# A cross-attention and feed-forward kernel: two stages in one block, the flag read through TensorE, and keys kept in long rows

## The chip, the cores and the metric

The kernel runs on one core of a Trainium2 chip. The metric is the device time of one execution in microseconds (us). It is taken from several executions, and one more execution was profiled. Engines: PE is TensorE, DVE is VectorE, ACT is ScalarE, POOL is GpSimd, SP is SyncE, which issues the DMAs.

## The reference

```python
x = x + xattn(layernorm(x), ctx, ctx, mask, ...)     # x: 16 x 512 x 512, ctx: 16 x 77 x 512, 16 heads of 32
x = x + ffn(layernorm(x), ...)
# xattn: q = LN(x) @ w_q.T + b_q; k, v from ctx; softmax(q k / sqrt(32), masked) v; @ w_out.T + b_out
# ffn(x): h = LN(x) * gamma + beta
#   y = silu(h @ w1 + b1), z = y @ w2 + b2, returns x + 0.5 z
#   w1 (512 x 2048) and w2 (2048 x 512) are integer codes - 128, times a scale per 128 rows and column
```

All is float32. The kernel keeps that precision by splitting each matmul operand into a high part (the 32-bit type that TensorE reads, fp32r) and a low part (the rest), and by adding three products of parts (high with high, high with low, low with high).

## The kernel before, in words

The work has three stages, and each is a block: all engines meet at its end before the next one begins.

**Stage 1** (`keys_and_values`) splits the weights and the context, and makes keys and values for all 16 sequences. The keys come in 16 tiles of 128 features by 308 keys (n = 0 to 15: four chunks c of four sequences, four feature groups g), of 12 matmuls each (L396). ACT writes the high part of a tile (L325) and DVE the low part (L361) into one of three buffers `k_out`, and SP stores the two parts with one DMA each (L280). The layout in memory is sequence, feature, part, group, key, so one DMA writes rows of 77 numbers, 308 bytes. A buffer is written again when its stores have landed. Eight PSUM banks hold the tiles, and a bank is free when DVE has made the low part. Then come ten tiles of values, of 12 matmuls each (L408): DVE adds the bias (L378), ACT makes the high part (L334), DVE the low part (L372), and SP stores rows of 4096 bytes (L286). Two steps that belong to attention are queued in between, the statistics of the first sequence on DVE (L149) and its normalization on ACT (L177).

**Stage 2** (`attention`) works through 16 sequences b, the middle ones in a loop over pairs. The order is written out by hand for each engine: for each of four head groups g, PE transposes the probabilities of sequence b in three pieces (T, L1033), makes scores and queries of the next one, projects a token tile of the sequence before (O, L1059) and weighs the values (V, L1047). All 512-wide results go through two `work` banks, all transposes through two `tbank` banks, scores through four `score` banks. DVE and ACT empty them: high and low parts of the transposed probabilities `pT` (L745, L865), of the weighed values `aT` (L785, L871), and the residual sum `res` (L909), to which POOL has added the output bias (L628). SP loads `res` from x and stores the sum to `x_kept_dram` (L574, L580). Beside this each sequence converts one of 16 blocks of feed-forward weights, which SP stores to `w_kept_dram` (L540). ACT adds up the magnitudes of the low parts of the codes (L777) and POOL gathers them in `lo_any` (L677); a flag says whether any low part is not zero.

`feed_forward_head` places what the third stage needs early over buffers that attention has finished with. In the last sequence (b = 15) SP loads there the first rows, the constants and the first two weight blocks (`UNDER` = 2), DVE takes the statistics after its last step of g = 3 (L1195 to L1253), POOL makes the scales after two bias additions (L1211 to L1226), and ACT normalizes to `h` (L1235) at the very end. POOL ends the stage with a reduction of `lo_any` over the partitions (`partition_all_reduce`, L713) and a comparison that writes `lo_used` (L715).

**Stage 3** (`feed_forward`). PE begins with 16 transposes of `h` (L1627), from which ACT and POOL make the high and low parts of `hT` (L1461, L1469, L1406). Then it reads `lo_used` into a register and branches:

```python
            start()
            pe.wait_ge(lo_known, 1)
            used = pe.value_load(lo_used[0:1, 0:1], min_val=0, max_val=1)
            with pe.If(used != 0):
                sequences(True)
            with pe.Else():
                sequences(False)
```

The second way leaves out the products with the low part of the codes, which are zero for these inputs. Each sequence has 16 steps f, each with 8 matmuls into four `g_bank` banks (L1654, L1657), from which ACT and DVE build `y` (L1476, L1563), ACT applies SiLU (L1484, L1485) and POOL makes the low part `a` (L1414). Two steps later PE runs 3 matmuls into `s_bank` (L1667) and 6 into three `z_bank` banks (L1682, L1685), which DVE, ACT and POOL add up. SP starts the stage with the loads of the remaining 14 weight blocks (L1183), the second sequence's rows (L1178) and the low parts (L1187). Line 98 is the helper `wait`, line 454 and line 216 are the ends of the blocks of stages 2 and 1.

Of the kernel before, what the change touches and what calls it, by code (L numbers as in the profile page):

```python
# [69 lines left out]
UNDER = 2  # L70
# [135 lines left out]
def keys_and_values(nc, head, ctxT, wT, b_k, b_v, k_dram, v_dram, w_q, w_o, k_diag, v_diag):  # L206
# [7 lines left out]
    NKO = 3  # L214
    NVO = 4
    with ExitStack() as ctx:
# [13 lines left out]
        k_out = [sb(f"k_out{i}", [P, 2, CHUNK], F32R) for i in range(NKO)]  # L230
# [21 lines left out]
        def _(sp):  # L252
# [23 lines left out]
            for n in range(NK):  # L276
                c, g = n // KT, n % KT
                sp.wait_ge(k_lo, n + 1)
                for part in (HI, LO):
                    sp.dma_start(  # L280
                        k_dram[c * CHUNK_B:(c + 1) * CHUNK_B, :, part, g, :].rearrange("b p k -> p b k").bitcast(F32),
                        k_out[n % NKO][:, part, :].rearrange("p (b k) -> p b k", k=KEYS).bitcast(F32),
                    ).then_inc(k_kept[n % NKO], 16)
# [5 lines left out]
            for i in range(NKO):  # L289
                sp.wait_ge(k_kept[i], 32 * len(range(i, NK, NKO)))  # L290
# [10 lines left out]
        def _(act):  # L301
# [18 lines left out]
            for n in range(NK):  # L320
                c, g = n // KT, n % KT
                act.wait_ge(full, n + 1)
                if n >= NKO:
                    act.wait_ge(k_kept[n % NKO], 32 * (n // NKO))
                nc.scalar.activation(k_out[n % NKO][:, HI, :], bank[n % NB][:, 0:CHUNK], ACT.Identity,  # L325
                                     bias=bk[:, g:g + 1]).then_inc(k_hi, 1)
                if n in (4, 8):
                    hi_w(1 + n // 4)
# [8 lines left out]
        def _(dve):  # L337
# [20 lines left out]
            for n in range(NK):  # L358
                g = n % KT
                dve.wait_ge(k_hi, n + 1)  # L360
                nc.vector.scalar_tensor_tensor(  # L361
                    out=k_out[n % NKO][:, LO, :], in0=bank[n % NB][:, 0:CHUNK], scalar=bk[:, g:g + 1],
                    in1=k_out[n % NKO][:, HI, :].bitcast(F32), op0=ALU.add, op1=ALU.subtract).then_inc(k_lo, 1)
# [87 lines left out]
def attention(nc, head, ff_head, x, mask, k_dram, v_dram, x2_dram, w_q, w_o, k_diag, v_diag, ff_weights, w_dram):  # L451


    with ExitStack() as ctx:
        def sb(name, shape, dt=F32):
            return ctx.enter_context(nc.sbuf_tensor(name, shape, dt))

        def sem(name):
            return ctx.enter_context(nc.semaphore(name))

        ident, bq, bo, x_sb = head.ident, head.bq, head.bo, head.x_sb
        bq_done, xn_done = head.bq_done, head.xn_done
        xT = sb("xT", [P, 2, KT, SEQ], F32R)
        qT = sb("qT", [P, 2, 2, SEQ], F32R)
        prob = sb("prob", [P, KT, TT, GK])
        neg_peak = sb("neg_peak", [P, KT, TT * HG])
        total = sb("total", [P, KT, TT * HG])
        inv = sb("inv", [P, KT, TT * HG])
        pT = sb("pT", [P, 2, 2, 3, SEQ], F32R)
        aT = sb("aT", [P, 2, 2, KT, SEQ], F32R)  # L470
        res = sb("res", [P, TT, DM])
        mask_sb = sb("mask_sb", [P, 2, TT, KEYS], I32)
        bias = sb("bias", [P, 2, TT, KEYS])
        q1, q2, s2 = ff_weights
        codes = sb("codes", [P, DW + CODES], I32)
        s2_row = sb("s2_row", [P, DW])
        scaled = sb("scaled", [P, DW])
        made = sb("made", [P, W_ROW], F32R)
        lo_sum = sb("lo_sum", [P, 2])
        minus_zero = sb("minus_zero", [P, 1])  # L480
        lo_any, lo_all, lo_used = ff_head.of_lo
        score = ctx.enter_context(nc.psum_tensor("score", [P, TT, 512], F32))
        work = [ctx.enter_context(nc.psum_tensor(f"work{i}", [P, 512], F32)) for i in range(2)]
        tbank = [ctx.enter_context(nc.psum_tensor(f"tbank{i}", [P, 512], F32)) for i in range(2)]

        mask_in, k_in, v_in = ([sem(f"{n}{i}") for i in range(2)] for n in ("mask_in", "k_in", "v_in"))
        res_in = [sem(f"res_in{t}") for t in range(TT)]
        x2_out = [sem(f"x2_out{t}") for t in range(TT)]
        bias_done, res_ready = sem("bias_done"), sem("res_ready")
        work_full, work_free = sem("work_full"), sem("work_free")  # L490
        t_full, t_hi, t_lo = sem("t_full"), sem("t_hi"), sem("t_lo")
        x_hi, q_hi, a_hi = sem("x_hi"), sem("q_hi"), sem("a_hi")
        score_full, masked, peaked = (sem(n) for n in ("score_full", "masked", "peaked"))
        exp_done, totalled, inverted, normed = (sem(n) for n in ("exp_done", "totalled", "inverted", "normed"))
        codes_in, made_kept, zero_set, any_set = (sem(n) for n in ("codes_in", "made_kept", "zero_set", "any_set"))
        code_f, code_hi, code_lo, lo_summed = (sem(n) for n in ("code_f", "code_hi", "code_lo", "lo_summed"))
# [3 lines left out]

        def run(eng, start, body, end):

            start()
            body(0, 0)
            body(1, 1)
            with eng.Fori(1, BATCH // 2 - 1) as pair:
# [769 lines left out]

# [532 lines left out]
```

## Time and profile before

| | |
|---|---|
| Median of three runs | 2007.03 us (2006.17 to 2008.08) |
| Profiled execution | 2008.7 us |
| Its span, first to last instruction | 2006.7 us |
| Mean granted TensorE clock | 0.982 |
| PE busy | 1891.8 us (94%) |
| DVE busy | 1619.5 us (81%) |
| ACT busy | 1421.6 us (71%) |
| POOL busy | 1208.0 us (60%) |
| DMA packets | 155114, of them 89760 under 512 bytes |

Busy is the time in which an engine had an instruction under way. The profiled execution lasted 2.0 us longer than its span, and is 1.7 us above the median of the runs. The granted clock is a share of the full TensorE clock; 1.00 is 2.4 GHz and 0.50 is 1.2 GHz.

### The profile page before, as it was taken

To read this page: it belongs to the slowest core of one execution; us is meant where nothing else is said; L and a number is where in the kernel's file an instruction comes from. 1 tells how busy PE (TensorE), PEld (TensorE's weight loads), DVE (VectorE), ACT (ScalarE), POOL (GpSimd) and SP (SyncE) were. 2 spreads that over 40 slices of the span, in tenths; PEclk is the share of its full clock that TensorE was granted. 3 is DMA by queue.
4 is the path that set the end of the run, shared out by engine and by line. 5 is a ranking of instruction groups with operands and counts; after the bars stand their busy time and mean duration, and the time that the engine had idled before them with its cause. 6 is when DMAs were issued, how large, how long until landed. Compare 5 with 4: busy or idle time off the path is not lost.

```text
span 2006.7 us, 34117 instructions
## 1 busy us (share of the span) xinstructions
PE 1891.8 (94%) x9080; PEld 1539.7 (77%) x9080; DVE 1619.5 (81%) x2357; ACT 1421.6 (71%) x2952; POOL 1208.0 (60%) x1021
## 2 busy tenths in 40 slices
PE   6678999999999999969999999999999999999998
PEld 6567888887888888756877877777778777777776
DVE  4478888888888888727888888888888888888887
ACT  3267777776777677627778778777777787778775
POOL 1024444444444444436788778777877787778776
PEclk9889999999999999989999999999999999999999
DMA  9723333333444333437101110111011001101100
GB/s 223 183 63 91 112 112 117 111 111 111 123 128 128 113 116 100 134 123 312 42 1 43 43 43 0 42 43 42 1 42 42 22 21 42 43 0 42 43 22 22
DMA packets 155114, 158.32 MB, mean 79 GB/s; under 512 B 89760, under 2 KB 102304, under 8 KB 152944
## 3 DMA queue, kind: packets, MB, share of 16 engines
q1 hardware_dynamic: 154992, 157.07, 26.0%
q14 instruction: 91, 0.75, 0.1%
q8 instruction: 31, 0.51, 0.1%
HBM read 96.61 MB, written 60.42 MB: 78 GB/s over the span
## 4 chain that ended last, share of the span: by engine, by line
PE 50%; ACT 2%; DVE 1%; POOL 1%; issue 1%; DVEq 0%; ACTq 0%; POOLq 0%
PE g_bank L1654 11%; PE g_bank L1657 11%; PE z_bank L1685 8%; PE z_bank L1682 8%; PE s_bank L1667 8%; PE g_bank L1697 1%; PE g_bank L1627 1%; DVE y L1563 1%; POOL a L1414 1%; ACT y L1476 0%; ACT h_f L1461 0%; DVE z_sum L1578 0%; ACT y L1485 0%; POOL hT L1406 0%; ACT a L1484 0%
## 5 line engine op out<-in xcount | busy, mean ns | idle before, releaser
L1563 DVE SCALAR_TENSOR_TENSOR y<-g_bank,s_col,y 128x512 f32<-128x512 f32 x768 | 575.6, 750 | 176.5 <-ACT y L1476 130.8
L1414 POOL TENSOR_TENSOR a<-y,a 128x512 fp32r<-128x512 f32 x256 | 331.9, 1296 | 184.4 <-ACT y L1485 172.7
L1426 POOL TENSOR_TENSOR z_sum<-z_sum,z_part 128x512 f32<-128x512 f32 x320 | 411.8, 1300 | 49.3 <-ACT z_part L1493 47.5
L1654 PE MATMUL g_bank<-hT,w 128*128 128x512 f32 x1024 | 409.3, 400 | 6.8 <-POOL hT L1406 5.7
L1657 PE MATMUL g_bank<-hT,w 128*128 128x512 f32 x1024 | 405.6, 396 | 0.0
L634 POOL TENSOR_TENSOR prob<-prob,inv 128x1232 f32<-128x1232 f32 x64 | 144.1, 2251 | 350.5 <-DVE inv L902 350.5
L1682 PE MATMUL z_bank<-a,w 128*128 128x512 f32 x768 | 312.6, 407 | 0.0
L1493 ACT ACTIVATE z_part<-z_bank,s_col 128x512 f32<-128x512 f32 x320 | 209.6, 686 | 134.3 <-PE z_bank L1685 131.8
L1685 PE MATMUL z_bank<-a,w 128*128 128x512 f32 x768 | 303.7, 395 | 0.0
L1578 DVE SCALAR_TENSOR_TENSOR z_sum<-z_bank,s_col,z_sum 128x512 f32<-128x512 f32 x400 | 283.6, 742 | 3.9 <-PE z_bank L1685 3.7
L755 ACT ACTIVATE prob<-prob,neg_peak 128x77 f32<-128x77 f32 x1024 | 275.1, 356 | 2.2 <-DVE neg_peak L894 2.2
L1654 PEld LDWEIGHTS g_bank<-hT,w 128*128 128x128 f32 x1024 | 192.7, 188 | 67.3 <-issue 8.1
L1667 PE MATMUL s_bank<-a,w 128*128 128x512 f32 x768 | 222.6, 398 | 5.7 <-POOL a L1414 5.7
L1657 PEld LDWEIGHTS g_bank<-hT,w 128*128 128x128 f32 x1024 | 192.7, 188 | 45.0
L1476 ACT ACTIVATE y<-g_bank,b_col,s_col 128x512 f32<-128x512 f32 x256 | 198.1, 774 | 29.1 <-PE g_bank L1657 18.4
L1011 PE MATMUL work<-xT,w_q 128*128 128x512 f32 x768 | 196.6, 405 | 1.4 <-DVE xT L852 1.4
L1059 PE MATMUL work<-w_o,aT 128*128 128x512 f32 x768 | 192.9, 401 | 1.5 <-DVE aT L871 1.5
L1667 PEld LDWEIGHTS s_bank<-a,w 128*128 128x128 f32 x768 | 142.3, 188 | 42.1 <-POOL a L1414 9.1
L1059 PEld LDWEIGHTS work<-w_o,aT 128*128 128x128 f32 x768 | 145.3, 191 | 35.3 <-DVE aT L871 1.9
L1484 ACT ACTIVATE a<-y 128x512 fp32r<-128x512 f32 x256 | 160.3, 626 | 11.2 <-PE z_bank L1685 11.2
L1685 PEld LDWEIGHTS z_bank<-a,w 128*128 128x128 f32 x768 | 144.7, 188 | 30.1
L1682 PEld LDWEIGHTS z_bank<-a,w 128*128 128x128 f32 x768 | 144.4, 188 | 30.5 <-DVE z_sum L1578 0.2
(105 smaller groups left out, 3040.9 us busy)
## 6 DMA issues: line engine op xcount, KB each, us to landing
x_sb<-in_x SPq DMA_DIRECT2D x16, 1024.0 KB, 5.9
res<-in_x SPq DMA_DIRECT2D x64, 256.0 KB, 3.6
w_kept_dram<-made SPq DMA_DIRECT2D x16, 1024.0 KB, 5.1
x_kept_dram<-res SPq DMA_DIRECT2D x64, 256.0 KB, 2.0
x<-x_kept_dram SPq DMA_DIRECT2D x16, 1024.0 KB, 5.1
out_x<-x SPq DMA_DIRECT2D x64, 256.0 KB, 2.3
w<-w_kept_dram SPq DMA_DIRECT2D x16, 576.0 KB, 13.1
codes<-in_fc_q SPq DMA_DIRECT2D x32, 256.0 KB, 5.4
```

The lines of the kernel that those rows point to most:

```text
L755: ins = nc.scalar.activation(tile, tile, ACT.Exp, scale=1.0, bias=neg_peak[:, g, t * HG + j:t * HG + j + 1])
L1059: mm = nc.tensor.matmul(to[:, :], aT[:, par, s, g, t * P:(t + 1) * P], w_o[:, m, g, :], start=(i == 0 and g == 0), stop=(i == 2 and g == K ...
L1414: nc.gpsimd.tensor_tensor(a[:, f % 2, LO, :], y[:, f % 2, :], a[:, f % 2, HI, :].bitcast(F32), ALU.subtract).then_inc(a_lo, 1)
L1426: nc.gpsimd.tensor_tensor(z_sum[:, c + 1, :], z_sum[:, c + 1, :], z_part[part_of(f, c)][:, :], ALU.add).then_inc(z_added, 1)
L1493: nc.scalar.activation(z_part[part_of(f, c)][:, :], z_bank[c][:, :], ACT.Copy, scale=s2_col[:, c, f:f + 1]).then_inc(z_scaled, 1)
L1563: nc.vector.scalar_tensor_tensor(out=y[:, f % 2, :], in0=g_bank[k][:, :], scalar=s1_col[:, k, f:f + 1], in1=y[:, f % 2, :], op0=ALU.mult, ...
L1578: nc.vector.scalar_tensor_tensor(out=z_sum[:, c + 1, :], in0=z_bank[c][:, :], scalar=s2_col[:, c, f:f + 1], in1=z_sum[:, c + 1, :], op0=AL ...
L1654: nc.tensor.matmul(g_bank[k][:, :], w[f][:, hi], hT[par][:, HI, k, :], start=True, stop=False)
L1657: nc.tensor.matmul(g_bank[k][:, :], w[f][:, hi], hT[par][:, LO, k, :], start=False, stop=True).then_inc(g_full, 1)
L1667: mm = nc.tensor.matmul(s_bank[:, :], w[f][:, (W2_HI, W2_LO)[s]], a[:, f % 2, m, :], start=(f == 0 and i == 0), stop=(f == NF - 1 and i == 2))
L1682: nc.tensor.matmul(z_bank[c][:, :], w[f][:, hi], a[:, f % 2, HI, :], start=True, stop=False)
L1685: nc.tensor.matmul(z_bank[c][:, :], w[f][:, hi], a[:, f % 2, LO, :], start=False, stop=True).then_inc(z_full, 1)
```

## The change

**Keys.** `k_out` holds a whole chunk (four sequences, both parts, four groups), there are two such buffers, and SP stores a chunk with one DMA once its four tiles are there. A row in memory is now 2464 bytes long.

**One block.** Attention and feed-forward hand out their programs for each engine, and one block runs the one after the other. The feed-forward banks are attention's own (`g_bank` is `score`, `s_bank` and `z_bank` are the `work` and `tbank` banks), and its buffers lie so that `hT0`, `h_f` and a third weight block (`UNDER` = 3) are over buffers that are free before attention's last steps. The steps around the seam are in a new order. DVE takes the first feed-forward statistics after g = 2 of the last sequence, ACT normalizes in g = 3 ahead of its high part of the weighed values, and POOL makes the scales with no bias addition ahead of them. PE transposes `h` before the last sequence's four projections. SP loads the third weight block when the values are weighed; it loads the other 13 once attention's last stores have landed.

**Flag.** PE transposes the column `lo_any` into one row of a `tbank` bank, DVE takes its maximum and compares it. The reduction on POOL is gone.

```diff
-    NKO = 3
+    NKO = 2
-        k_out = [sb(f"k_out{i}", [P, 2, CHUNK], F32R) for i in range(NKO)]
+        k_out = [sb(f"k_out{i}", [P, CHUNK_B, 2, KT, KEYS], F32R) for i in range(NKO)]
...
+            for c in range(NC):
+                sp.wait_ge(k_lo, c * KT + KT)
+                sp.dma_start(
+                    k_dram[c * CHUNK_B:(c + 1) * CHUNK_B].rearrange("b p t g k -> p b (t g k)").bitcast(F32),
+                    k_out[c % NKO][:, :, :, :, :].rearrange("p b t g k -> p b (t g k)").bitcast(F32),
+                ).then_inc(k_kept[c % NKO], 16)
...
-                if n >= NKO:
-                    act.wait_ge(k_kept[n % NKO], 32 * (n // NKO))
+                if g == 0 and c >= NKO:
+                    act.wait_ge(k_kept[c % NKO], 16 * (c // NKO))
...
@@ attention, SP, end @@
             for t in range(TT):
                 load_res(LAST, t)
+            sp.wait_ge(work_full, ordinal("V3", LAST) + 1)
+            ff_head.load_w(sp, UNDER - 1)
             keep_made(LAST)
...
@@ attention, POOL, end @@
-            for t in range(2):
-                add_bo(LAST, t)
             ff_head.on_gpsimd(pool)
             lo_scaled(LAST)
-            for t in range(2, TT):
-                add_bo(LAST, t)
             gather_lo(LAST, 1)
-            pool.wait_ge(any_lo, NF + 1)
-            nc.gpsimd.partition_all_reduce(lo_all[:, :], lo_any[:, :], P, RMAX).then_inc(all_lo, 1)
-            pool.wait_ge(all_lo, 1)
-            nc.gpsimd.tensor_scalar(lo_used[:, :], lo_all[:, :], 0.0, None,
-                                    ALU.is_gt).then_inc(ff_head.lo_known, 1)
...
@@ attention, ACT, body, g == 3, ahead of a_his(b, par, 2) @@
+                    if isinstance(b, int) and b == LAST:
+                        ff_head.on_scalar(act)
...
@@ attention, DVE @@
+        def read_flag():
+            dve.wait_ge(lo_turned, 1)
+            nc.vector.tensor_reduce(lo_all[0:1, :], tbank[0][0:1, 0:P], AX.X, ALU.max).then_inc(all_lo, 1)
+            dve.wait_ge(all_lo, 1)
+            nc.vector.tensor_scalar(lo_used[0:1, :], lo_all[0:1, :], 0.0, None,
+                                    ALU.is_gt).then_inc(ff_head.lo_known, 1)
...
-                    if g == 3 and isinstance(b, int) and b == LAST:
+                    if g == 2 and isinstance(b, int) and b == LAST:
                         ff_head.on_vector(dve)
...
             for t in range(TT):
+                if t == 2:
+                    read_flag()
                 project(LAST, t)
...
@@ attention, PE @@
+    def turn_flag(pe):
+        pe.wait_ge(any_lo, NF + 1)
+        pe.wait_ge(t_lo, tiles)
+        nc.tensor.transpose(tbank[0][0:1, 0:P], lo_any[:, 0:1], ident[:, :]).then_inc(lo_turned, 1)
+
+    def banks_drained(pe):
+        pe.wait_ge(work_free, works)
+        pe.wait_ge(t_lo, tiles)
...
+    g_bank, s_bank, z_bank = attn.score, attn.work[0], [attn.work[1]] + attn.tbank
...
@@ feed-forward, PE, fc2_scaled @@
+                if f == 0 and first(b):
+                    attn.banks_drained(pe)
...
+        block = whole.enter_context(nc.Block())
...
+        @block.gpsimd
+        def _(pool):
+            attn.on_gpsimd(pool)
+            for t in range(2):
+                attn.add_last_bo(pool, t)
+            for k in range(KT):
+                ffn.first_lo(pool, k)
+                if k < 2:
+                    attn.add_last_bo(pool, 2 + k)
+            ffn.on_gpsimd(pool)
...
+        @block.tensor
+        def _(pe):
+            attn.on_tensor(pe)
+            ffn.turn_first(pe)
+            for t in range(TT):
+                attn.project_last(pe, t)
+                if t == 0:
+                    attn.turn_flag(pe)
+            ffn.on_tensor(pe)
```

## Rows read from the trace of the kernel before

**Rows 1.** Page, part 1: busy us, share of the span, instructions.
```profile
PE 1891.8 (94%) x9080; PEld 1539.7 (77%) x9080; DVE 1619.5 (81%) x2357; ACT 1421.6 (71%) x2952; POOL 1208.0 (60%) x1021
```

**Rows 2.** Timeline of PE, stage 1: start us, us, operation, idle before it and releaser.
```profile
10.07 20.45 PE L396 MATMUL kv_bank<-ctx_split,w_k 128*128 128x308 f32 x132 [10.07 <-DVE w_k L341]
...
59.44 17.13 PE L408 MATMUL kv_bank<-w_v,ctx_split 128*128 128x512 f32 x72 [1.06 <-DVE k_out L361]
89.65 1.94 PE L999 MATMUL tbank<-ident,x_sb 128*128 128x128 f32 x8 [13.09 <-PEq L216]
```

**Rows 3.** Timeline of PE from the last sequence to the feed-forward's transposes.
```profile
859.45 0.64 PE L1033 MATMUL tbank<-ident,prob 128*102 128x128 f32 x4 [1.96 <-DVE pT L865]
859.85 4.58 PE L1059 MATMUL work<-w_o,aT 128*128 128x512 f32 x12
...
872.91 11.37 PE L1059 MATMUL work<-w_o,aT 128*128 128x512 f32 x48 [1.50 <-DVE aT L871]
897.87 3.42 PE L1627 MATMUL g_bank<-ident,h 128*128 128x128 f32 x16 [13.59 <-PEq L454]
```

**Rows 4.** Timeline of PE, the feed-forward's start.
```profile
906.96 0.77 PE L1654 MATMUL g_bank<-hT,w 128*128 128x512 f32 x1 [5.66 <-POOL hT L1406]
...
916.22 0.96 PE L1667 MATMUL s_bank<-a,w 128*128 128x512 f32 x3 [0.61 <-POOL a L1414]
```

**Rows 5.** Waits, 0 to 130 us: total us, times, longest.
```profile
ACT k_out L325 <- DMA k_kept_dram<-k_out: 33.1, 13, 12.2
```

**Rows 6.** DMA issues, 0 to 92 us: count, size of one, median us to landing.
```profile
k_kept_dram<-k_out SPq DMA_DIRECT2D x32, 154.0 KB, 5.9
v_kept_dram<-v_out SPq DMA_DIRECT2D x9, 512.0 KB, 2.7
```

**Rows 7.** The tile k_kept_dram, 0 to 92 us: ns min/median/max, first and last start.
```profile
L280 SPq DMA_DIRECT2D k_kept_dram<-k_out x32: 372/508/3317, 21.5 to 68.0; - x32
```

**Rows 8.** Page, part 6: DMA issues, KB each, median us to landing.
```profile
w_kept_dram<-made SPq DMA_DIRECT2D x16, 1024.0 KB, 5.1
x_kept_dram<-res SPq DMA_DIRECT2D x64, 256.0 KB, 2.0
```

**Rows 9.** Timeline of DVE, the last operation of stage 1.
```profile
84.15 0.69 DVE L372 TENSOR_TENSOR v_out<-w_raw,v_out 80x512 fp32r<-80x512 f32 x1 [0.28 <-ACT v_out L334]
```

**Rows 10.** Timeline of DVE, last sequence: the last step of g = 2, and the statistics.
```profile
857.29 0.69 DVE L871 TENSOR_TENSOR aT<-work,aT 128x512 fp32r<-128x512 f32 x1 [2.02 <-ACT aT L785]
858.71 1.29 DVE L865 TENSOR_TENSOR pT<-tbank,pT 103x512 fp32r<-103x512 f32 x2 [0.73 <-ACT pT L745]
...
867.82 0.69 DVE L1195 BATCH_NORM_STATS2 stats<-x 128x6 f32<-128x512 f32 x1
...
870.72 0.18 DVE L1253 TENSOR_SCALAR s_col<-s_col 128x48 f32<-128x48 f32 x1
```

**Rows 11.** Timeline of POOL, the end of stage 2.
```profile
874.76 2.54 POOL L628 TENSOR_TENSOR res<-res,bo_row 128x512 f32<-128x512 f32 x2 [14.35 <-DMA res<-in_x]
...
889.59 0.38 POOL L713 PARTITION_ALL_REDUCE lo_all<-lo_any  x1 [5.90 <-issue]
897.11 0.26 POOL L715 TENSOR_SCALAR lo_used<-lo_all 128x1 int32<-128x1 f32 x1 [7.14 <-issue]
```

**Rows 12.** Sequencer rows by source line: duration ns min/median/max, first and last start.
```profile
L454 PEldq DRAIN  x1: 4357/4357/4357, 880.0 to 880.0; - x1
L1745 PEldq TENSOR_LOAD <-lo_used x1: 489/489/489, 897.9 to 897.9; - x1
L1746 PEldq COMPARE_BRANCH  x1: 7902/7902/7902, 898.8 to 898.8; - x1
L1731 PEldq COMPARE_BRANCH  x6: 83/215/223, 1172.3 to 1855.2; - x6
```

**Rows 13.** Windows: busy us of each engine, granted clock, DMA share, GB/s.
```profile
905.00:907.00 2.00, 0.04 (x1) 0.07 (x1) 0.00 (x0) 0.00 (x0) 0.99 (x1) 0.50 1.05 415
```

**Rows 14.** The tile w, 820 to 915 us: all loads of weight blocks.
```profile
DMA to landing us min/median/max: 4.4/14.6/17.8
```

More of the change, by code:

```diff
@@ L67 @@
 LAST = BATCH - 1
-UNDER = 2
+UNDER = 3
 class AttentionHead:
@@ L1154, in feed_forward_head @@
     h = place("h", [P, TT, DM])
-    w = []
-    for f in range(NF):
-        w.append(place(f"w{f}", [P, W_ROW], F32R))
-        assert f >= UNDER or at[0] <= base + free
+    w = [place(f"w{f}", [P, W_ROW], F32R) for f in range(UNDER - 1)]
+    assert at[0] <= base + free
+    hT0, h_f = place("hT0", [P, 2, KT, SEQ], F32R), place("h_f", [P, 2, SEQ])
+    w.append(place(f"w{UNDER - 1}", [P, W_ROW], F32R))
+    assert at[0] <= base + free_late
+    w += [place(f"w{f}", [P, W_ROW], F32R) for f in range(UNDER, NF)]
     const_in, halved = sem("const_in3"), sem("halved")
@@ L1243, in on_sync @@
             sp.dma_start(to[:, :, :], of).then_inc(const_in, 16)
-        for f in range(UNDER):
+        for f in range(UNDER - 1):
             load_w(sp, f)
@@ L1771, in xattn_ffn @@
-        feed_forward(nc, ff_head, out)
+        free_late = free + 4 * (2 * 3 * 2 * KT * P)
+        ff_head = feed_forward_head(nc, whole, free, free_late, x2_dram, w_dram, ident, gamma, beta, s1, b1,
+                                    s2_col, b2_col)
+        w_q = whole.enter_context(nc.sbuf_tensor("w_q", [P, 2, KT, DM], F32R))
+        k_diag = whole.enter_context(nc.sbuf_tensor("k_diag", [P, 2, 2 * KT, GK], F32R))
+        x_sb = whole.enter_context(nc.sbuf_tensor("x_sb", [P, TT, DM], F32))
@@ new lines, in xattn_ffn, with _ @@
+        ffn = feed_forward(nc, whole, ff_head, attn, out)
+        block = whole.enter_context(nc.Block())
+        @block.sync
+        def _(sp):
+            attn.on_sync(sp)
+            ffn.on_sync(sp)
+        @block.gpsimd
[3 more added lines that the diff above has]
+                attn.add_last_bo(pool, t)
+            for k in range(KT):
+                ffn.first_lo(pool, k)
+                if k < 2:
+                    attn.add_last_bo(pool, 2 + k)
+            ffn.on_gpsimd(pool)
@@ L1774, with _ @@
+        @block.scalar
+        def _(act):
+            attn.on_scalar(act)
+            ffn.on_scalar(act)
+        @block.vector
+        def _(dve):
+            attn.on_vector(dve)
+            ffn.on_vector(dve)
+        @block.tensor
+        def _(pe):
+            attn.on_tensor(pe)
+            ffn.turn_first(pe)
+            for t in range(TT):
+                attn.project_last(pe, t)
+                if t == 0:
+                    attn.turn_flag(pe)
+            ffn.on_tensor(pe)
 def kernel(x, ctx_1024, mask_Bx1xSxS2_ik0, L0_xattn_w_q, L0_xattn_b_q, L0_xattn_w_k, L0_xattn_b_k, L0_xattn_w_v,
```

1905 lines of the change are left out of this document (943 added, 962 removed).

## The prediction

> **What bounds the kernel now.** I read the page first: PE is busy for 94% of the span [rows 1]. A change that keeps all matmuls can therefore gain only where PE stands still. The waits and the timeline of PE show three such places: 13.09 us before attention's first transpose [rows 2], 13.59 us before the feed-forward's first transpose [rows 3], and 5.66 us before its first product [rows 4]. The change works at exactly these. The two steady stages keep their instructions and their order, and I cost them at nothing: PE covers them, as it did before.
>
> **Stage 1, the keys.** ACT waited 33.1 us, 13 times, for key stores to land [rows 5]. There are 32 of them, of 154 KB each [rows 6]; SP issued them from 21.5 to 68.0 us, one per 1.5 us [rows 7]. The stores, not PE, set the pace: PE did key and value matmuls from 10.07 us with gaps and had nothing from 76.56 us, which is 89.65 less 13.09 [rows 2]. Without the waits PE needs 192 key matmuls at 20.45/132 = 0.155 us and 120 value matmuls at 17.13/72 = 0.238 us [rows 2], together 58.3 us. It would end at 10.07 + 58.3 = 68.4 us.
>
> Is it free of waits with the new stores? A chunk is 1232 KB in one DMA. The rows bound its landing: at the pace of the value stores, 2.7 us for 512 KB in rows of 4096 bytes, it is 6.5 us, and at the pace of the block stores, 5.1 us for 1024 KB, 6.1 us [rows 6, 8]; at the bytes per time of the short rows it is 8 stores' worth, 8 × 1.5 = 12 us. I take 6, since 2464 bytes are nearer to 4096 than to 308. The first chunk's store goes out near 23 us behind loads; with the longest wait of before, 12.2 us [rows 5], it lands by 35, and the second by 38. That holds ACT at most until 35 for the third chunk and until 38 for the fourth. PE has eight banks, so it is not stopped: its value tile r needs the low part of key tile 8 + r, and it gets to the first at 39.8 us. DVE and ACT need about 1.4 us for a value tile against PE's 2.86, so they may begin as late as 50 us and still be level at the end.
>
> After PE's last product come the bias addition, the high part and the low part, some 2.3 us with DVE's 0.69 for one [rows 9], so DVE ends at 70.7. From DVE's end to PE's first transpose it was 89.65 − 84.84 = 4.81 us, for the last value store and the meeting of the engines [rows 2, 9], and that stays. Attention starts at 75.5 instead of 89.65: **−14.1 us**.
>
> **The seam, moved steps.** DVE's first feed-forward statistics last from 867.82 to 870.90, 3.1 us. They now follow the end of 857.29's operation at 857.98, and the low parts of `pT` behind them, which began at 858.71, begin at 861.0 [rows 10]. PE's third piece waited for exactly those [rows 3], so PE loses **2.3 us** and so does what follows. (The 12 matmuls behind took 4.58 us and not 2.84, at a low clock [rows 3]; a longer standstill before them may add up to 1.1 more, and I take 0.) If ACT and POOL find room for their steps in the same stretch, as POOL's 14.35 us of idling before its bias addition suggests [rows 11], the normalization is there at 868, before PE wants it. Its 16 transposes took 3.42 us at a low clock [rows 3]; at full clock I take 1.9. They stand between the last weighing and the first projection, where PE waited 1.50 us for `aT` anyway [rows 3], so they cost 0.4. The projections start at 872.91 + 2.7 = 875.6 and, at the old 11.37 us, end at 887.0. POOL's two bias additions and four low parts interleave at 1.3 us each [rows 11] from 875.8, when the residual rows land: the last low part is there at 886. SP's wait for three stored blocks and not two was met long before; the third block's load goes out near 875.5, behind the residual loads and ahead of the stores, far from its use, and delays none of them by more than its issue. The flag's one transpose and DVE's two small operations I put at 0.6 us on DVE, between two projections 2.8 us apart; nothing waits for them but the flag. The wait for drained banks is met by then.
>
> **The seam, what goes.** POOL's reduction kept the block open until 897.37 [rows 11], and with the barrier and the transposes PE stood or idled through 884.28 to 906.96 but for 3.42 us. What is late next is the register and the branch. The branch took 7.90 us on PE's sequencer, from 898.8 to 906.7, while the DMA engines were full (415 GB/s) [rows 12, 13]; the 5.66 us put down to POOL [rows 4] are this. The sequencer, however, runs ahead of the array: its drain began at 880.0 and waited 4.36 us for the last matmuls [rows 12]. Shifted by 2.7 it reaches the flag at 882.7, the flag is there at about the same time, load and registers take 0.9, and the branch begins at 883.6, with 3.4 us of matmuls still queued. Its price is bounded by a loop's branch, 0.08 to 0.22 us, and 7.90 us [rows 12]. The DMA engines are nearly idle at that moment (only stores of 256 KB, 2.0 us each [rows 8]), so I take 3 us, near a lone transfer: it is hidden, and the array goes from the last projection to the first product at 887.0. That is **−20.0 us**.
>
> The Trainium skill, "Runtime: NRT & Kernel Launch", section "Instruction fetch mechanics", says that a taken branch whose target lies outside the prefetched pages stalls until a DMA has brought the page. By that rule the merged block does not remove the stall, it only moves it; the row of 7.90 us agrees that there is one. Were all of it exposed, the seam would give 4.5 us less.
>
> From the first product to the first `s_bank` product it was 9.26 us [rows 4], begun at half clock, 1.2 GHz [rows 13]. The array now comes warm out of 11 us of projections. Eight to sixteen matmuls at 0.2 us less each would be 1.6 to 3.2; the rest is the chain of ACT, DVE and POOL, which no clock shortens. Below, nothing. I take **−1.6**. From there PE is continuous in both kernels.
>
> One new limit: SP loads the fourth block when the last store has landed, at 888.2 + 2.5, and it lands 4.4 us later, the shortest of its kind [rows 14], at 895.1. PE wants it after the first `s_bank` group, at 894.6 + 2.2 = 896.8. This cushion is under 2 us. I cost it at nothing, with 5 us as its upper end.
>
> **Sum.** −14.1 − 20.0 − 1.6 = −35.7 us against the profiled 2008.7 us: 1973.0. The median of the runs is 1.7 lower, so 1971.3.
>
> **The rivals.**
> A, the forecast: 1971.3, chance 0.6.
> B, the branch is exposed. The same 7.90 us from 883.6 end at 891.5: 4.5 us more, 1975.8. For it: the only such branch in the trace. Against: the full DMA engines beside it. Chance 0.15. This is also what the rule of "Instruction fetch mechanics" would give if the fetch is as long on quiet engines.
> C, the weights run dry: the fourth block, or the fifth behind 1024 KB of rows, comes up to 5 us late: 1976. Chance 0.1.
> D, the key stores cost by the byte and not by the row: four of 12 us end where 32 ended, stage 1 gains nothing, 1985.4. For it: the first stores already queued behind loads. Against: the block stores of 1024 KB, with long rows, landed at twice the bytes per time [rows 7, 8]. Chance 0.12. This is also the case in which half the change doesn't do what it says.
> E, slower. The buffers and banks lie elsewhere; if that makes POOL's and ACT's accesses collide, each feed-forward step grows; it is (1855.2 − 1172.3)/160 = 4.27 us, from five passes of a loop over two sequences of 16 steps [rows 12]. The whole gain is spent when 256 steps grow by 0.14 us, and at 0.2 us the time is 2022. Nothing in the rows speaks for it. Chance 0.03.
>
> **The numbers.** A measurement here tells from no change what is over 0.2%, 4 us. A to D are faster by more, 0.97; E gives slower 0.02 and same 0.01. The range takes in A, B and C with the bounds of A: 3.2 instead of 1.6 in the ramp and a warmer start of attention give 1967; C on top of a stage 1 that gains only 8 of its 14 us gives 1982. D and E, 0.15, are outside.
>
> **What would show it.** Right: 4 key stores and no waits of ACT over 7 us in all after 34 us; PE without a gap from 10 to 68 us; attention at 75 to 76; 16 transposes of `h` before the last 48 projection matmuls; no idle of PE over 1 us between the last projection and the first product; a clock of 1.00 there. Wrong: a branch row that ends after the array has run dry (B), a wait of L1654 for w (C), waits of ACT for key stores of 12 us (D), a step over 4.3 us (E).

## The result, and the profile after

The changed kernel takes 1991.51 us (median of 4 runs, 1988.14 to 1994.11), the kernel before took 2007.55 us beside it (4 runs, 2006.17 to 2008.23). The ratio is 0.9924, with a 95% interval from 0.9912 to 0.9937. That is 16 us faster, where 36 were forecast, and outside the range of 1967 to 1982. The profiled execution took 1993.69 us.

Page, parts 1 and 3, of the changed kernel: busy us, share of the span, instructions; queue: packets, MB.

```profile
span 1991.6 us, 34066 instructions
PE 1876.8 (94%) x9081; PEld 1541.2 (77%) x9081; DVE 1617.9 (81%) x2359; ACT 1425.1 (72%) x2952; POOL 1206.3 (61%) x1019
...
q14 instruction: 112, 0.91, 0.2%
```

PE is busy for 15.0 us less than in [rows 1], although it does the same matmuls and one transpose more. And the queue that fetches instructions moved 112 packets; it was 91 before. Both were to matter.

**Stage 1** went as forecast. Timeline of PE, changed kernel, as in [rows 2]:

```profile
10.36 30.05 PE L396 MATMUL kv_bank<-ctx_split,w_k 128*128 128x308 f32 x192 [10.36 <-DVE w_k L340]
40.25 27.94 PE L408 MATMUL kv_bank<-w_v,ctx_split 128*128 128x512 f32 x120
74.25 1.94 PE L1037 MATMUL tbank<-ident,x_sb 128*128 128x128 f32 x8 [6.06 <-PEq L216]
```

All 192 key and 120 value matmuls now stand in two rows without a gap, and attention begins at 74.25 and not 89.65. DMA issues and a wait of ACT in the same stretch, against [rows 5, 6]:

```profile
k_kept_dram<-k_out SPq DMA_DIRECT2D x4, 1232.0 KB, 6.1
```

```profile
ACT k_out L323 <- DMA k_kept_dram<-k_out: 5.0, 1, 5.0
```

A chunk of 1232 KB lands in 6.1 us (6 were taken), and ACT waits once, 5.0 us.

**The seam** went as forecast too. Timeline of PE, changed kernel, against [rows 3, 4]:

```profile
884.75 1.09 PE L1071 MATMUL tbank<-ident,prob 128*102 128x128 f32 x4 [4.14 <-DVE pT L866]
885.50 5.07 PE L1004 MATMUL work<-w_o,aT 128*128 128x512 f32 x12
...
897.37 1.91 PE L1638 MATMUL score<-ident,h 128*128 128x128 f32 x16
899.04 3.02 PE L1004 MATMUL work<-w_o,aT 128*128 128x512 f32 x12
901.90 0.27 PE L1012 MATMUL tbank<-ident,lo_any 128*1 128x128 f32 x1
901.92 8.61 PE L1004 MATMUL work<-w_o,aT 128*128 128x512 f32 x36
911.06 0.47 PE L1672 MATMUL score<-hT,w 128*128 128x512 f32 x1 [0.53 <-issue]
...
918.38 0.96 PE L1687 MATMUL work<-a,w 128*128 128x512 f32 x3
```

The wait in front of the third piece grew from 1.96 to 4.14 us: the statistics. The 13.59 and 5.66 us of standing are gone; 0.53 us is left, and that is the branch. PE's sequencer, against [rows 12]:

```profile
L1760 PEldq COMPARE_BRANCH  x1: 3807/3807/3807, 907.1 to 907.1; - x1
```

It ends at 910.9, and the array's last projection ended at 910.53.

**The two steady stages** did not stay as they were. The branch at the end of each loop gives the length of a pass. PE's sequencer in the loops of attention and of the feed-forward, kernel before (the second is in [rows 12]) and changed kernel:

```profile
L506 PEldq COMPARE_BRANCH  x6: 83/218/234, 311.6 to 785.3; - x6
```

```profile
L517 PEldq COMPARE_BRANCH  x6: 83/218/234, 296.3 to 808.6; - x6
L1746 PEldq COMPARE_BRANCH  x6: 83/215/223, 1171.0 to 1842.9; - x6
```

A pass of attention (two sequences) took (785.3 − 311.6)/5 = 94.7 us and takes (808.6 − 296.3)/5 = 102.5. A pass of the feed-forward took (1855.2 − 1172.3)/5 = 136.6 and takes (1842.9 − 1171.0)/5 = 134.4. In us, from PE's starts in both traces:

| stretch | before | after | difference | forecast |
|---|---|---|---|---|
| start to attention's first transpose | 89.65 | 74.25 | −15.4 | −14.1 |
| to the last V-product's end | 781.8 | 823.3 | +41.5 | +2.3 |
| to the first feed-forward product | 35.5 | 13.5 | −22.0 | −22.3 |
| to the first `s_bank` product | 9.3 | 7.3 | −1.9 | −1.6 |
| to the end | 1090.4 | 1073.3 | −17.2 | 0 |
| sum | 2006.7 | 1991.6 | −15.0 | −35.7 |

(The forecast's −20.0 for the seam had the statistics' 2.3 us set off against it.) So two things were to be found: what costs attention's loop 7.8 us a pass, and what gives the feed-forward 17 us.

**The lead in attention.** The waits of ACT in 250 to 850 us, changed kernel:

```profile
ACT pT L746 <- issue: 40.6, 10, 5.3
```

The kernel before has no such row. "issue" is time in which the engine waited for nothing that the profile shows. The timeline of ACT shows where, around the jump back at 298.7 us:

```profile
298.63 0.60 ACT L786 ACTIVATE aT<-work 128x512 fp32r<-128x512 f32 x1 [1.49 <-PE work L1085]
299.12 0.30 ACT L771 ACTIVATE made<-scaled 128x128 fp32r<-128x128 f32 x1
302.30 0.60 ACT L746 ACTIVATE pT<-tbank 103x512 fp32r<-103x512 f32 x1 [2.87 <-issue]
307.55 0.60 ACT L746 ACTIVATE pT<-tbank 103x512 fp32r<-103x512 f32 x1 [4.66 <-issue]
```

ACT stands twice, ahead of the loop's first instruction and again four instructions later (the sequencer's own steps among them are left out of these rows), and so in each of the passes after the first. In the kernel before the two activations of L745 stand in one row there, 314.67 to 315.75 us, with no idling. In both kernels a pass is 278 records of ACT in the trace, the sequencer's included; what differs is where it begins: 325 records stand ahead of it before, and 314 after. The eleven are waits. ACT waited for key stores at 13 tiles and waits at 2 now, and a second semaphore costs an instruction of its own. What ACT stands for shows in the queue that fetches instructions. DMA queues in 320 to 780 us, the middle of the loop, changed kernel (packets, MB):

```profile
q14 instruction: 21, 0.17, 0.1%
```

The kernel before fetched nothing there, in nearly five passes; 21 packets is also the difference between 91 and 112. In the first of the halts above one of them starts at 300.6 us, and in the second one at 305.3.

The Trainium skill, "Runtime: NRT & Kernel Launch", section "Instruction fetch mechanics", says that an engine's instruction memory is refilled in blocks of 256 instructions, that most engines hold two, and that a jump outside the held blocks waits for a fetch. By that a loop of 278 instructions covers two blocks or three, depending on where it begins. The trace agrees in that the same loop fetches from one place and not from the other; the size of a block no run here measured.

### The profile page after: what moved, and what is told of

Read it like the earlier page. It is cut to its first block, busy times and chain, and to the rows that moved or that the text cites. A ratio compares the mean times of both kernels' runs of the same rounds, so it can differ in the third digit from the quotient of the medians.

```text
span 1991.6 us, 34066 instructions
## 1 busy us (share of the span) xinstructions
PE 1876.8 (94%) x9081; PEld 1541.2 (77%) x9081; DVE 1617.9 (81%) x2359; ACT 1425.1 (72%) x2952; POOL 1206.3 (61%) x1019
## 4 chain that ended last, share of the span: by engine, by line
PE 72%; DVE 11%; issue 6%; ACT 6%; POOL 1%; ACTq 0%; DVEq 0%; POOLq 0%
PE score L1672 11%; PE score L1675 10%; PE work L1049 8%; PE work L1687 8%; PE work L1004 6%; PE work L1085 6%; PE tbank L1702 5%; PE tbank L1705 5%; PE work L1705 3%; PE tbank L1071 3%; PE work L1702 3%; DVE y L1576 2%; ACT prob L756 2%; DVE total L901 2%; DVE pT L866 2%
## 5 line engine op out<-in xcount | busy, mean ns | idle before, releaser
L1576 DVE SCALAR_TENSOR_TENSOR y<-score,s_col,y 128x512 f32<-128x512 f32 x768 | 575.6, 750 | 136.3 <-ACT y L1490 95.7
L1672 PE MATMUL score<-hT,w 128*128 128x512 f32 x1024 | 404.6, 395 | 2.5 <-issue 0.5
L1675 PE MATMUL score<-hT,w 128*128 128x512 f32 x1024 | 399.5, 390 | 0.0
L1507 ACT ACTIVATE z_part<-tbank,s_col 128x512 f32<-128x512 f32 x320 | 209.8, 687 | 117.1 <-PE tbank L1705 108.5
L1672 PEld LDWEIGHTS score<-hT,w 128*128 128x128 f32 x1024 | 192.1, 188 | 64.8 <-DVE y L1576 14.7
L1687 PE MATMUL work<-a,w 128*128 128x512 f32 x768 | 218.9, 393 | 5.0 <-POOL a L1431 4.9
L1675 PEld LDWEIGHTS score<-hT,w 128*128 128x128 f32 x1024 | 192.3, 188 | 37.4
L1490 ACT ACTIVATE y<-score,b_col,s_col 128x512 f32<-128x512 f32 x256 | 198.3, 775 | 30.8 <-PE score L1675 17.8
L1702 PE MATMUL tbank<-a,w 128*128 128x512 f32 x512 | 206.3, 403 | 0.0
L1705 PE MATMUL tbank<-a,w 128*128 128x512 f32 x512 | 199.9, 391 | 0.0
L1591 DVE SCALAR_TENSOR_TENSOR z_sum<-work,s_col,z_sum 128x512 f32<-128x512 f32 x240 | 178.2, 742 | 3.5 <-PE work L1705 3.5
L1687 PEld LDWEIGHTS work<-a,w 128*128 128x128 f32 x768 | 142.4, 188 | 37.7 <-POOL a L1431 8.4
L1049 PEld LDWEIGHTS work<-xT,w_q 128*128 128x128 f32 x768 | 144.9, 195 | 30.7 <-DVE xT L853 1.8
```

The lines of the kernel that those rows point to most:

```text
L1049: mm = nc.tensor.matmul(to[:, :], w_q[:, s, k, g * P:(g + 1) * P], xT[:, m, k, :], start=(i == 0 and k == 0), stop=(i == 2 and k == KT - 1))
L1507: nc.scalar.activation(z_part[part_of(f, c)][:, :], z_bank[c][:, :], ACT.Copy, scale=s2_col[:, c, f:f + 1]).then_inc(z_scaled, 1)
L1576: nc.vector.scalar_tensor_tensor(out=y[:, f % 2, :], in0=g_bank[:, k, :], scalar=s1_col[:, k, f:f + 1], in1=y[:, f % 2, :], op0=ALU.mult, ...
L1672: nc.tensor.matmul(g_bank[:, k, :], w[f][:, hi], hT[par][:, HI, k, :], start=True, stop=False)
L1675: nc.tensor.matmul(g_bank[:, k, :], w[f][:, hi], hT[par][:, LO, k, :], start=False, stop=True).then_inc(g_full, 1)
L1687: mm = nc.tensor.matmul(s_bank[:, :], w[f][:, (W2_HI, W2_LO)[s]], a[:, f % 2, m, :], start=(f == 0 and i == 0), stop=(f == NF - 1 and i == 2))
```

## The experiments

Two theories for attention. **P**: ACT's loop has come to begin just ahead of the end of such a block, and each pass fetches twice. **M**: the merged block, the new buffers or the long rows of keys cost it the time. For the feed-forward's pace there were at first **X**, the place of the PSUM banks, and **Y**, the place of the buffers in SBUF; then **S**, the place of the moving operand against the weights, and **T**, the place in the program or the merged block. The kernel before had medians of 2010.5 to 2010.7 us beside all of these runs; the ratios are to these. `e4`, `e6` and `e9` start from the kernel before, the others from the changed kernel, and from `e5` on with the eleven waits of `e1_pad11`.

### Eleven waits put back: `e1_pad11`

```diff
                 if g == 0 and c >= NKO:
                     act.wait_ge(k_kept[c % NKO], 16 * (c // NKO))
+                if n in (1, 2, 3, 4, 5, 6, 7, 9, 10, 11, 13)[:11]:
+                    act.wait_ge(c_in[0], 16)
```

> The changed kernel with 11 more instructions on ACT in stage 1: waits on a load that landed long before, put on eleven of the key tiles, as many as the change took away. Theory P (the change shortened ACT's program by 11 instructions, so that the attention loop's head came to lie just before the end of a page of instructions, and each jump back fetches two pages): no idle of ACT by issue of over 1 us in the loop, a pass of two sequences at 94.7 us as before the change and not 102.5, attention some 38 us shorter, the whole about 1953 us. Rival M (one long block, or the new layout of buffers, slows the loop): a pass stays at 102 us and the whole at 1990 us.

Measured: 1954.03 us (4 runs), ratio 0.9717 [0.97, 0.9733]. Page, part 3, of this kernel, and its ACT around the same jump:

```profile
q14 instruction: 91, 0.75, 0.1%
```

```profile
297.29 0.30 ACT L773 ACTIVATE made<-scaled 128x128 fp32r<-128x128 f32 x1
297.49 1.08 ACT L748 ACTIVATE pT<-tbank 103x512 fp32r<-103x512 f32 x2
```

The semaphore waited for had long been set, so the waits do nothing but take up room in the program. They are worth 37 us by the medians and 40 by the two spans (1991.6 and 1951.1): no idling by issue, the packets back at 91 and none of them in 320 to 780 us, a pass back at 94.4 us. P holds and M falls.

### Six waits, and three: `e2_pad6`, `e3_pad3`

The same edit with `[:6]` and with `[:3]`.

> As before with 6 extra instructions. In the changed kernel ACT stalled once ahead of the loop's first instruction and again after four of them. Theory P: a shift by 6 puts the loop's head behind the page's end, so this is as fast as with 11, about 1953 us, with no stall. Rival M, and a rival by which the loop needs its exact old place: the stalls stay, 1990 us.

Measured: 1954.68 us in one run, no idling by issue, 86 packets.

> As before with 3 extra instructions. Theory P: the first instruction of the loop is still ahead of the page's end, so both stalls per pass stay, now with one instruction between them and not four; a pass at about 102 us and the whole at 1990 us, as without the extra instructions. If instead each extra instruction took its share, the pass would be at about 100 us.

Measured: 2001.7 us in one run, with a pass of 104.9 us. The halts are there, as P has it, but the time is 10 us above the changed kernel's, where 1990 was expected. Its waits of ACT and its timeline at the jump:

```profile
ACT pT L748 <- issue: 41.5, 5, 9.0
```

```profile
304.27 1.08 ACT L748 ACTIVATE pT<-tbank 103x512 fp32r<-103x512 f32 x2 [7.12 <-issue]
```

With three instructions more the two halts have joined into one of up to 9.0 us. ACT stands about as long in all (41.5 and 40.6 us), and why one long halt costs a pass 2.4 us more than two short ones no run shows. So the edge lay between three and six instructions behind the loop's head, where the second halt of the changed kernel stood (four). The edge itself is in no row; its place follows from these three kernels.

### The key change alone: `e4_keys_alone`, `e6_keys_waits`

The kernel before with `k_out` as chunks, its stores and its waits as in the first part of the diff above, nothing else.

> The kernel before with the long key rows alone: two blocks, the reduction on POOL and the order around the seam as they were. Theory P: stage 1 is 15.4 us shorter as in the changed kernel, but ACT's program is 11 instructions shorter too, so attention gains two stalls per pass, 38 us: about 2007 - 15 + 38 = 2030 us, slower than before. Rival M (the merged block or its layout is to blame): no stalls, 1992 us.

Measured: 2028.36 us (4 runs), ratio 1.0082 [1.0065, 1.0099]. Waits of ACT:

```profile
ACT pT L745 <- issue: 37.4, 9, 5.6
```

Attention began at 73.8 us, and from the last V-product to the first feed-forward product it was 34.2 us, near the 35.5 of before. The part of the change that gained 15.4 us in stage 1 was, alone, a loss of 18.

> The kernel before with the new key stores alone, as in e4_keys_alone (2028.36 us), and 11 waits put back on ACT, so that its loop begins where it did in memory. Theory P (the loop's instructions are fetched twice in each pass when the loop begins just ahead of the end of a page): no idle of ACT put down to issue in the loop, attention's stretch back from 819.0 to 781 us, the time about 2028.4 - 38 = 1990 us, 16 to 18 us under the kernel before. Rival M (long rows of keys, read back, cost the loop its time): stays at 2028.

Measured, with the eleven waits: 1991.37 us, ratio 0.99 [0.9883, 0.9916]. The key change is worth 19 us by the medians (17 by the profiled spans, 2006.7 and 1989.5), once the loop lies well.

### The banks: `e5_banks`

The banks are handed out in the order `work`, `tbank`, `score`, so the feed-forward has each where the kernel before had it.

```diff
-    score = ctx.enter_context(nc.psum_tensor("score", [P, TT, 512], F32))
...
+    score = ctx.enter_context(nc.psum_tensor("score", [P, TT, 512], F32))
```

> The changed kernel with 11 waits put back on ACT (as in e1_pad11, 1954.03 us, from its last V-product to the end unchanged), and its PSUM banks handed out in another order: work, tbank, score instead of score, work, tbank, so that the feed-forward has each of its banks where the kernel before had it. Question: from the first s_bank product to the end it took 1090.4 us before and 1073.3 to 1075.7 us with the change, and the matmuls of 512 columns there start 234 ns apart before and 227 ns apart with the change (medians). Theory X, the place of the banks: the spacing goes back to 234 ns, the stretch to 1090 us, the time to about 1969 us. Theory Y, the place of the buffers in SBUF: 227 ns, 1075 us, 1954 us as in e1_pad11. Attention may move too: its banks are in new places, by theory X by some us, by Y by nothing (780.9 us from its first transpose to its last V-product).

Measured: 1953.68 us (4 runs), ratio 0.9714 [0.9698, 0.973]; 1075.6 us from the first `s_bank` product to the end. The stretch was 1075.7 in `e1_pad11`. The order of the banks counts for nothing here, X is out, and Y was left.

### Where the operands lie: `e9` to `e12`

The tile rows of `hT` in 1300 to 1400 us show the pace (ns min/median/max; PE's matmuls overlap, so this is not the distance of starts, which is 234 ns before and 227 after). Kernel before, then changed kernel:

```profile
L1654 PE MATMUL g_bank<-hT,w x94: 392/394/497, 1299.8 to 1399.7; 128*128 128x512 f32 x94
L1657 PE MATMUL g_bank<-hT,w x94: 388/396/401, 1300.0 to 1400.0; 128*128 128x512 f32 x94
```

```profile
L1672 PE MATMUL score<-hT,w x96: 387/389/500, 1299.8 to 1398.7; 128*128 128x512 f32 x96
L1675 PE MATMUL score<-hT,w x96: 387/389/398, 1300.1 to 1398.9; 128*128 128x512 f32 x96
```

Over the 4008 starts in the kernel before that followed one another without a stop, the distance was 233.2 ns in the mean, with a standard deviation of 1.9, and it was the same within 0.1 ns whether ACT, DVE or POOL was busy at the time or not. The addresses of the buffers suggested theory **S**: what counts is the place of the moving operand against the weights, modulo 256 bytes. First, the kernel before with 224 free bytes:

```diff
+        gap = sb("gap", [P, 56])
         x2 = [head.x2_0, sb("x2_1", [P, TT, DM])]
```

> The kernel before, with nothing but 224 bytes left free ahead of the feed-forward's second row buffer, so that x2_1, hT, h_f, y, a and the sums lie 224 bytes higher. Question: why matmuls of 512 columns start 234 ns apart in the feed-forward before (median) and 227 ns apart with the change, as they still did in e5_banks with the banks of before. The addresses of the two layouts: the weight blocks lie at 224 modulo 256 bytes in both; hT and a, the moving operands, at 0 before and at 224 with the change; xT, pT at 96 before and 224 with the change, aT at 96 in both. The spacings seen in attention: queries 232 ns before and 230 with the change, weighed values 232 and 231, projections 232 and 232. Theory S: the offset of the moving operand to the weights modulo 256 bytes sets the pace: 227 ns, the stretch from the first s_bank product to the end from 1090 to 1075 us, the time 15 to 17 us under the kernel before. Rival T: the place in the program or the merged block sets it: 234 ns and no gain.

Measured: 1992.67 us against 2010.71, ratio 0.9918 [0.9898, 0.9938]; 1074.1 us from the first `s_bank` product to the end, from 1090.4.

```profile
L1655 PE MATMUL g_bank<-hT,w x96: 387/389/499, 1300.9 to 1399.4; 128*128 128x512 f32 x96
L1658 PE MATMUL g_bank<-hT,w x96: 388/389/398, 1301.1 to 1399.6; 128*128 128x512 f32 x96
```

One line that computes nothing gives the old kernel as much as the whole change gave. By the kernels' addresses `hT` lies a multiple of 512 bytes off the weights in the changed kernel and 256 bytes more than such a multiple here, and the pace is the same; so what counts does not go by multiples of 512. Then 32 bytes the other way, `hT`, `a` and what goes with them alone (`e11`), and all of the feed-forward's buffers together (`e12`):

```diff
+    at[0] += 32
     hT0, h_f = place("hT0", [P, 2, KT, SEQ], F32R), place("h_f", [P, 2, SEQ])
+    at[0] += 224
...
+    gap = head.place("gap", [P, 8])
     x2 = [head.x2_0, head.place("x2_1", [P, TT, DM])]
```

```diff
-    base = (nc.sbuf_base + 31) // 32 * 32
+    base = (nc.sbuf_base + 31) // 32 * 32 + 32
```

> e1_pad11 with hT, h_f, y, a, the second row buffer and the sums of the feed-forward 32 bytes higher in SBUF modulo 256, the weight blocks where they were modulo 256: the offset of the kernel before (hT and a at 0, w at 224). Theory S: the spacing goes back to 234 ns, the stretch from the first s_bank product to the end from 1075.7 to 1090 us, the time to about 1969 us. Rival T: 227 ns, 1954 us.

Measured: 1972.11 us in one run, 1091.1 us for the stretch.

```profile
L1680 PE MATMUL score<-hT,w x96: 388/396/398, 1299.8 to 1399.8; 128*128 128x512 f32 x96
L1677 PE MATMUL score<-hT,w x95: 392/394/502, 1300.0 to 1399.6; 128*128 128x512 f32 x95
```

The medians are those of the kernel before to the nanosecond. The run also lost 3.3 us between attention's first transpose and its last V-product, as `e2_pad6` did. All of it was lost ahead of the loop's first jump, 224.4 us behind the first transpose and not 221.1, and the clock was lower there, in `e2_pad6` too, which has no gap. The window of 90 to 110 us in `e1_pad11` and then in `e11` (busy us of each engine, granted clock, DMA share, GB/s):

```profile
90.00:110.00 20.00, 13.60 (x66) 11.37 (x65) 15.49 (x24) 12.75 (x36) 3.47 (x3) 0.82 0.07 17
```

```profile
90.00:110.00 20.00, 14.16 (x64) 12.25 (x63) 16.27 (x25) 11.26 (x30) 3.46 (x3) 0.72 0.04 2
```

> e1_pad11 with all that the feed-forward has in SBUF 32 bytes higher, the weight blocks too, so that hT, a and w lie at 0 modulo 256. It tells two forms of theory S apart: if the offset between moving operand and weights counts, the spacing stays at 227 ns and the time at 1954 us; if the moving operand's own place counts (224 is good, 0 is bad), 234 ns and about 1969 us. A third outcome, under 227 ns, would say that full alignment is better than both.

Measured: 1952.14 us in one run.

```profile
L1674 PE MATMUL score<-hT,w x97: 387/389/505, 1299.8 to 1399.7; 128*128 128x512 f32 x97
```

With weights and moving operand shifted alike the good pace stays. It is the difference of the two that counts, not the place of either. In these runs `hT` and `a` moved together with the sums and a row buffer. Last, the same lever where the change had not pulled it, `aT` against `w_o`:

```diff
+    gap_a = sb("gap_a", [P, 32])
     aT = sb("aT", [P, 2, 2, KT, SEQ], F32R)
+    gap_b = sb("gap_b", [P, 32])
```

> e1_pad11 with 128 free bytes ahead of aT and 128 behind it, so that aT lies at 224 modulo 256 like the weights w_o, and all buffers behind it keep their place modulo 256. Theory S: the 768 projection matmuls start 227 ns apart and not 232.7, 4 us less in attention where PE is what it waits for, about 1950 us. Rival T: 232 ns and 1954 us. By a rule on PE's other waits the gain may also go into idle time of PE, then the spacing alone falls.

Measured: 1949.5 us (4 runs, 1947.89 to 1950.82), ratio 0.9694 [0.9678, 0.971], the fastest kernel here. Timeline of PE, one token tile's projection in `e1_pad11` and in `e10_at_gap`:

```profile
491.17 2.96 PE L1006 MATMUL work<-w_o,aT 128*128 128x512 f32 x12
493.97 2.24 PE L1087 MATMUL work<-pT,v_diag 103*128 103x512 f32 x9
```

```profile
490.36 2.88 PE L1008 MATMUL work<-w_o,aT 128*128 128x512 f32 x12
493.08 2.25 PE L1089 MATMUL work<-pT,v_diag 103*128 103x512 f32 x9
```

Twelve products took 2.80 us from start to start of what follows, and take 2.72; 64 such tiles would give 5 us. Here only `aT` moved against its weights, and its starts came 227.3 ns apart in the mean where they had been 232.7. Attention's stretch fell by 2.8 us, the time by 4.5, between two sets of runs.

### The seam, by its parts: `e7_flag_pool`, `e8_late_h`

In `e7` POOL reduces `lo_any` as in the kernel before, behind `gather_lo(LAST, 1)`, and PE's transpose and DVE's two operations are gone.

> e1_pad11 with the flag made as before: reduction of lo_any over the partitions and comparison on POOL, ahead of its last bias additions and low parts, and neither transpose nor maximum. In the kernel before the reduction with its comparison held POOL until 897.37, some 13 to 14 us after the sum before it. My theory: the low parts of hT stand behind it on POOL, which had them at 866.1 in e1_pad11; they come some 13 us later, and the first product with them, so that the stretch from the last V-product to the first feed-forward product grows from 13.8 to 24 to 27 us and the whole to about 1965. Rival: the reduction fits into POOL's idle time of 5.1 us and PE's queue, and it costs under 4 us.

Measured: 1965.28 us in one run. Timeline of POOL, then of PE:

```profile
864.66 0.38 POOL L722 PARTITION_ALL_REDUCE lo_all<-lo_any  x1 [8.85 <-issue]
872.00 0.26 POOL L724 TENSOR_SCALAR lo_used<-lo_all 128x1 int32<-128x1 f32 x1 [6.96 <-issue]
872.24 2.48 POOL L640 TENSOR_TENSOR res<-res,bo_row 128x512 f32<-128x512 f32 x2
```

```profile
855.48 5.83 PE L1009 MATMUL work<-w_o,aT 128*128 128x512 f32 x24
874.34 7.14 PE L1009 MATMUL work<-w_o,aT 128*128 128x512 f32 x24 [13.02 <-DVE res L917]
```

The reduction holds POOL from 855.8 to 872.2 us. PE then stands 13.0 us, in the midst of the projections: the bias additions behind the reduction are late, so DVE can't empty a `work` bank. The stretch was 27.65 us, just over the 24 to 27 expected, and the low parts of `hT`, which I had named, were not what PE waited for. The flag's new way is worth 14 us of the seam (13.84 in `e1_pad11`) and 11 of the time.

In `e8` the statistics are back behind g = 3 and the normalization behind `sum_lo`; PE's 16 transposes stand behind the four projections, and POOL adds all biases first.

> e1_pad11 with the new order of steps undone, and the merged block and the flag through TensorE kept: DVE's statistics after g = 3 and not g = 2, ACT's normalization after its last weighed values, PE's 16 transposes of h behind the four projections, POOL's four bias additions ahead of its four low parts. My theory: PE gets 2.3 us back ahead of the last V-product (attention 778.6 instead of 780.9 us), and then stands 3 to 6 us between the transposes and the first product, for ACT's and POOL's parts of hT; from the last V-product to the first feed-forward product 18 to 20 us instead of 13.8. In all +2 to +5 us. Rival: the order is what the seam gains by, +10 us or more.

Measured: 1959.53 us in one run, 5.5 us more. Timeline of PE:

```profile
867.03 1.91 PE L1639 MATMUL score<-ident,h 128*128 128x128 f32 x16
871.27 0.64 PE L1673 MATMUL score<-hT,w 128*128 128x512 f32 x1 [2.33 <-POOL hT L1420]
871.71 0.63 PE L1676 MATMUL score<-hT,w 128*128 128x512 f32 x1
```

Attention was 1.9 us shorter (779.0), the seam 4.8 longer (18.6), and the first stretch of the feed-forward 3.0 longer (10.3): behind the gap the matmuls take 0.63 us and not 0.39. Windows of this kernel:

```profile
867.00:872.00 5.00, 2.67 (x19) 2.20 (x18) 0.69 (x1) 4.13 (x7) 2.54 (x2) 0.94 0.17 59
872.00:878.00 6.00, 5.68 (x13) 3.56 (x13) 2.54 (x4) 3.10 (x5) 2.55 (x2) 0.50 0.91 302
```

The granted clock fell from 0.94 to 0.50, that is to 1.2 GHz, after PE had stood 2.33 us behind 1.9 us of small transposes. The new order is worth 5 to 6 us, some 3 of them by the clock. Neither order nor flag alone made the seam's 22 us, and the merged block was not run without both of them, so its own share is not shown.

## Why the prediction was wrong

**The step that failed** is in its first paragraph: "The two steady stages keep their instructions and their order, and I cost them at nothing: PE covers them, as it did before." It failed twice, with opposite signs, and that the time came out 20 us above the forecast and not some 37 is luck: the second miss hid part of the first.

- In attention the loop keeps its instructions but not its place in ACT's program. The key change takes eleven instructions away ahead of it, and each pass then halts twice while instructions are fetched: +38.6 us of PE's time in five passes, against 40.6 us of halts (shown by `e1` to `e4` and `e6`). PE covered next to none of it.
- In the feed-forward the matmuls keep their number but not their pace. The new layout moved `hT` and `a` from 32 to 0 bytes (modulo 256) off the weights: −17.2 us (shown by `e9`, `e11` and `e12`). That is 4.0 ns for each of 256 × 17 = 4352 matmuls. The starts that follow without a stop came 5.4 ns closer in the mean (233.2 and 227.8); part of that was lost again at the starts behind transposes and waits.

Rival E had the right place in view, the new addresses of buffers and banks, with the wrong sign and the wrong engines (POOL and ACT, where it was PE). It had 0.03.

**Stage 1**: −15.4 where −14.1 was forecast. The chunk's landing (6.1 us for 6), the number of stores and the gapless PE are as said. PE took 57.8 us for both kinds (58.3 forecast); the rest is the meeting, which took less: PE's end to the first transpose is 6.06 us, where 2.3 + 4.81 were taken. Rival D, a price by the byte, is out.

**The seam**: 13.5 us from the last V-product to the first product, where the working gives 13.3. The statistics cost PE 2.2 us (2.3), the transposes took 1.91 us (1.9). The branch took 3.8 us (3) and was hidden but for 0.53, so B is out. It took 7.90 us beside full DMA engines and 3.81 us at a mean DMA share of 0.39; in the experiments it took 7.2 to 7.3 us with two blocks and 3.4 to 4.6 with one. The fourth weight block was there in time, and C is out.

**The ramp**: −1.9 for −1.6, by the clock as forecast.

With ACT's loop in its place (`e1_pad11`) the same change has a span of 1951.1 us, where the forecast has 2006.7 − 35.7 = 1971.0. The 19.9 us between them are 14.7 for the feed-forward's pace, 3.2 in attention (the statistics cost 1.9 by `e8` where 2.3 were taken, and 2.8 are left, which the closer starts of queries and weighed values can account for), 2.3 in stage 1 and 0.3 in the ramp, less 0.6 in the seam. What stays open is small: the feed-forward ran 2.5 us faster in the changed kernel (134.4 us a pass) than in `e1_pad11` (134.9) with the same layout.

## What to carry to other kernels

A loop's cost on an engine can depend on where its first instruction lies in that engine's program. After any change ahead of a loop, compare the length of a pass, and look for idling put down to issue behind the jump and for more packets in the instruction queue; a few harmless instructions ahead of the loop put it right here. Try to lay the moving operand and the weights of each hot matmul at the same offset modulo 256 bytes; here it paid for `hT` and `a` together, and for `aT` alone. Where a change is costed step by step, ask of the parts that "stay the same" whether their addresses do.

## What the runs showed of the hardware

- An ACT loop of some 278 instructions was tried at four places in ACT's program: where the changed kernel has it, and 3, 6 and 11 instructions further, the last of which is its place before. It ran without a halt at the last two and lost 8 us a pass at the first and some 10 at the second, where instructions were fetched in every pass. A halt lasted 2.9 to 5.6 us, two joined up to 9.0.
- Matmuls of 128 x 512 started 227 ns apart (median) with the moving operand 0 bytes off the weights modulo 256, 234 ns at 32 bytes, and 232 ns with `aT` 128 bytes off `w_o`, always at the full clock. `xT` against `w_q`, from 128 to 0 bytes off, went from 232.4 to 229.6 ns in the mean. Other offsets were not tried, and which part of TensorE or SBUF makes the difference no run shows.
- The order of PSUM banks moved nothing that could be measured: 1953.7 us against 1954.0.
- The partition reduction on POOL, busy for 0.38 us by its row, held the engine for 16.4 us with its comparison.
